# Attention on one Trainium2 core: one pool of seven PSUM banks, keys attended to in pairs of units, peaks and triangle on GpSimd

## What was changed

One pool of seven banks serves pieces, scores and transposes; the plan picks a bank for each. A bank holds one head's scores, so an exponential covers 512 columns instead of 1024. Probabilities have four buffers instead of two, and two units (at a block's end three, if their number is odd) are attended to one after the other. Splitting the maxima moves to GpSimd, and the triangle is no longer added to the scores by a matmul: GpSimd zeroes it in the probabilities. The loop is gone, all four groups are written out, the plan is made anew, and the second group's loads are issued ahead of the first store of maxima.

```diff
-            BLOCKS = 2 * NB
+            BLOCKS = NG * NB
+            GATHERED = 6
+            BANKS = (0, 1, 2, 3, 4, 5, 7)
+            DEEP = 4
+            TEAM = 2
...
-                self.probs = [[take(2, QB) for _ in range(2)] for _ in range(2)]
+                self.probs = [take(G, QB) for _ in range(self.DEEP)]
...
-            RING = (4, 5, 7)
-            LOOK = 3
...
+                plans = [self.lay_out(eager, ahead) for eager in (0, 60, 120, 200) for ahead in (1.3, 1.6, 2, 3)]
+                self.steps = min(plans, key=lambda x: x[0])[1]
+            def lay_out(self, eager, ahead):
+                cell, hop, drain = 1 / 2.4, 205, 240
...
+                while an < self.BLOCKS or wait_sums:
+                    could, bank = [], min(free, key=free.get)
+                    if wait_peaks:
+                        could.append((max(split[wait_peaks[0]], free[bank]), 0, "peaks"))
+                    if wait_sums:
+                        could.append((max(summed[wait_sums[0]], free[bank]), 1, "sums"))
+                    if pn < self.BLOCKS and (pn < NB or pn - NB in q_free) and (
+                            pn < 2 * NB or pn // NB - 2 in k_free) and (
+                            pn + pk / len(self.pieces[pn % NB]) < ahead + sn + (
+                                su / len(self.units[sn % NB]) if sn < self.BLOCKS else 0)):
+                        since = max(free[bank], q_free.get(pn - NB, 0.0), k_free.get(pn // NB - 2, 0.0))
+                        could.append((since, 2 + (vector > scalar), "piece"))
+                    if sn < self.BLOCKS and sn in landed and issued - attended < self.DEEP:
+                        could.append((max(landed[sn], free[bank]), 2 + (vector <= scalar), "score"))
+                    if an < self.BLOCKS:
+                        team = self.teams[an % NB][at]
+                        if all((an, u) in ready for u in team):
+                            since = max(ready[an, u] for u in team)
+                            if at == 0 and an:
+                                since = max(since, summed[an - 1])
+                            could.append((since, 4, "attend"))
+                    first = min(c[0] for c in could)
+                    since, _, what = min((c for c in could if c[0] <= max(first, tensor + eager)),
+                                         key=lambda c: c[1])
+                    tensor = max(tensor, since)
+                    if tiled != (what == "attend"):
+                        tensor, tiled = tensor + drain / 2, not tiled
...
+            def teams_of(self, b):
+                n = len(self.units[b])
+                firsts = list(range(0, n - n % self.TEAM, self.TEAM))
+                return [range(x, n if x == firsts[-1] else x + self.TEAM) for x in firsts]
...
+                def wait_bank(before):
+                    if before is not None:
+                        reader, number = before
+                        eng.wait_ge(self.ring_read if reader == "vector" else self.probs_ready, number + 1)
...
+                def score(n, u, j, bank, before):
+                    b, par = n % NB, n // NB % 2
+                    k0, r, _, q0, _ = self.units[b][u]
+                    if u == 0 and j == 0:
+                        eng.wait_ge(self.peaks_landed, 16 * (n + 1))
+                    wait_bank(before)
+                    eng.matmul(PS[0:r, bank, q0:QB], self.k[par][0:SCORE_ROWS, j, k0:k0 + r],
+                               self.q[b][0:SCORE_ROWS, j, q0:QB], start=True, stop=True).then_inc(self.scores_ready, 1)
...
-                            last = eng.matmul(PS[:, j, q0:q0 + P], identity16[:], mask_kq[:], start=False, stop=True)
...
+                def attend(n, team):
...
+                    for u in self.teams[b][team]:
+                        count = self.count(n, u)
+                        _, r, t, q0, masked = self.units[b][u]
                         if masked:
+                            eng.wait_ge(self.probs_masked, self.masked_before(n, u))
+                        else:
+                            eng.wait_ge(self.probs_ready, G * (count + 1))
+                        for j in range(G):
+                            last = eng.matmul(PS[VW * j:VW * (j + 1), self.GATHERED, q0:QB], self.v[par][0:r, t, j, :],
+                                              self.probs[count % self.DEEP][0:r, j, q0:QB],
+                                              start=(u == 0), stop=(u == len(self.units[b]) - 1))
+                        last.then_inc(self.probs_used, 1)
...
-                    eng.activation(self.probs[count % 2][pair][0:r, :, q0:QB], PS[0:r, 2 * pair:2 * pair + 2, q0:QB],
+                    if j == 0 and count >= self.DEEP:
+                        eng.wait_ge(self.probs_used, count - self.DEEP + 1)
+                    eng.wait_ge(self.scores_ready, G * count + j + 1)
+                    eng.activation(self.probs[count % self.DEEP][0:r, j, q0:QB], PS[0:r, bank, q0:QB],
                                    ACT.Exp).then_inc(self.probs_ready, 1)
...
-                    link(it, eng.tensor_copy(self.peak_parts[:, 0, :], self.peak[:, 0, :]))
-                    link(it, eng.tensor_tensor(self.peak[:, 1, :], self.peak[:, 0, :], self.peak_parts[:, 0, :],
-                                               ALU.subtract))
-                    link(it, eng.tensor_copy(self.peak_parts[:, 1, :], self.peak[:, 1, :]))
-                    eng.tensor_tensor(self.peak_parts[:, 2, :], self.peak[:, 1, :], self.peak_parts[:, 1, :],
-                                      ALU.subtract).then_inc(self.peaks_split, 1)
...
+                def find_peaks(n, r):
+                    b = n % NB
+                    eng.wait_ge(self.ring_read, r + 1)
                     if n:
+                        eng.wait_ge(self.peaks_split, n)
...
+                def split_peaks(n):
+                    eng.wait_ge(self.peaks_found, n + 1)
+                    if n:
+                        eng.wait_ge(self.ring_read, copied[n - 1] + 1)
+                    eng.tensor_copy(self.peak_parts[:, 0, :], self.peak[:, 0, :]).then_inc(self.peaks_chain, 1)
+                    eng.wait_ge(self.peaks_chain, 3 * n + 1)
+                    eng.tensor_tensor(self.peak[:, 1, :], self.peak[:, 0, :], self.peak_parts[:, 0, :],
+                                      ALU.subtract).then_inc(self.peaks_chain, 1)
+                    eng.wait_ge(self.peaks_chain, 3 * n + 2)
+                    eng.tensor_copy(self.peak_parts[:, 1, :], self.peak[:, 1, :]).then_inc(self.peaks_chain, 1)
+                    eng.wait_ge(self.peaks_chain, 3 * n + 3)
+                    eng.tensor_tensor(self.peak_parts[:, 2, :], self.peak[:, 1, :], self.peak_parts[:, 1, :],
+                                      ALU.subtract).then_inc(self.peaks_split, 1)
+                def mask(n, u):
+                    count = self.count(n, u)
+                    _, _, _, q0, _ = self.units[n % NB][u]
+                    square = self.probs[count % self.DEEP][:, :, q0:q0 + P]
+                    eng.wait_ge(self.probs_ready, G * (count + 1))
+                    eng.affine_select(square, square, pattern=[[0, G], [1, P]], compare_op=ALU.is_ge, fill=fill, base=0,
+                                      channel_multiplier=-1).then_inc(self.probs_masked, 1)
...
+                load_group(1)
+                for what, n, x, _ in self.steps:
...
+                        store_peaks(n)
+                    elif what == "score" and x == (len(self.units[b]) - 1, G - 1) and group + 1 < NG:
+                        eng.wait_ge(self.scores_ready, G * self.count(n + 1))
+                        load_queries(b, group + 1)
+                    elif what == "attend" and x == len(self.teams[b]) - 1 and b == NB - 1 and group + 2 < NG:
+                        eng.wait_ge(self.probs_used, self.attended_after(n))
+                        load_group(group + 2)
...
```

More of the change, by code:

```diff
@@ L608, in __init__ @@
                 self.attended = XN[:] if i != 1 else take(NT, D)
-                self.peaks = take(SPB * G, 8)
+                self.peaks = [take(SPB * G, 8) for _ in range(2)]
                 self.peak = take(3, SPB * G)
@@ L612, in __init__ @@
                 self.peak_rows = take(P, dt=BF16)
-                self.inverse = take(SPB, G)
+                self.inverse = [take(SPB, G) for _ in range(2)]
                 self.k_landed = [sem(f"{name}_k_landed{i}") for i in range(2)]
@@ L639, in plan @@
                 self.units = [self.units_of(b) for b in range(NB)]
[L641 to L679, removed]
-                    if what == "piece":
[L681 to L686, removed]
-                    elif what == "peaks":
-                        tensor = max(tensor, split + signal) + 60
-                        vector = max(vector, tensor + signal) + 300
-                        landed[n] = vector + 2500
-                    else:
[L692 to L708, removed]
-                        at += 1
```

(186 more changed lines are left out.)

204 lines of the change are left out of this document (96 added, 108 removed).

## What the kernel has to compute

```python
x = x + cross_attention(layernorm(x), ctx)            # keys: 1601 of the context
x = x + ffn0(layernorm(x))                            # causal self-attention (2048 keys), then 8 experts, 2 a row
x = x + attention1(layernorm(x), ctx)                 # keys: 1601 of the context and 2048 own, own ones causal
x = x + ffn1(layernorm(x))
# each attention, per head:
weights = softmax(q @ k.T * scale)                    # float32 accuracy; later keys masked
out = weights @ v
```

## The kernel as it stood

| what | value |
|---|---|
| median of the runs | 3349.0 us |
| span of the profiled execution | 3346.7 us |
| TensorE (PE) busy | 3010.8 us, 90% |
| VectorE (DVE) busy | 2271.8 us, 68% |
| ScalarE (ACT) busy | 1639.1 us, 49% |
| GpSimd (POOL) busy | 134.5 us, 4% |
| maxima of the pieces on VectorE (L950) | 1822.3 us in 3023 instructions |
| exponentials on ScalarE (L916) | 1348.9 us in 1472 instructions |
| attends on TensorE (L873) | 747.3 us in 5888 instructions |

### One profiled run, no edit

How to read it: one execution, slowest core, us unless ns; L and a number is a source line. 1 busy time by engine, 2 the same in 40 slices (tenths; PEclk the granted TensorE clock), 3 DMA queues, 4 the chain that set the end, 5 groups by cost and what they waited for, 6 DMA issues and landing times. The chain is left out here.

```text
span 3346.7 us, 55743 instructions
## 1 busy us (share of the span) xinstructions
PE 3010.8 (90%) x17420; PEld 1311.7 (39%) x17421; DVE 2271.8 (68%) x4315; ACT 1639.1 (49%) x2218; POOL 134.5 (4%) x113
## 2 busy tenths in 40 slices
PE   7699999998879999972999846999999999999997
PEld 4233323333433434451666522333333333333454
DVE  4688878885668878842222256888888788888523
ACT  3266666664325565540222130566666666666521
POOL 1000000001000000003000131000000000000000
PEclk8699999998969999985999975899999999999999
DMA  6411110101350220225001155200300300310100
GB/s 219 125 31 24 28 36 11 36 16 49 126 87 11 49 51 9 50 87 190 30 31 31 39 144 114 51 6 6 67 6 6 63 11 6 43 30 6 38 7 19
DMA packets 151308, 166.27 MB, mean 50 GB/s; under 512 B 17974, under 2 KB 128769, under 8 KB 150788
## 3 DMA queue, kind: packets, MB, share of 16 engines
q1 hardware_dynamic: 147972, 154.51, 19.0%
q0 software_dynamic: 3072, 8.39, 0.8%
HBM read 109.97 MB, written 52.24 MB: 48 GB/s over the span
## 5 line engine op out<-in xcount | busy, mean ns | idle before, releaser
L950 DVE TENSOR_REDUCE arena<-PS 128x1 f32<-128x512 f32 (+5 forms) x3023 | 1822.3, 663 | 302.9 <-PE PS L831 295.8
L916 ACT ACTIVATE arena<-PS 128x1024 f32<-128x1024 f32 (+4 forms) x1472 | 1348.9, 965 | 943.2 <-PE PS L854 698.7
L831 PE MATMUL PS<-arena 96*128 96x512 bf16 (+7 forms) x4188 | 1019.0, 332 | 78.0 <-DMA arena<-k_parts_own 54.3
L854 PE MATMUL PS<-arena 99*128 99x512 bf16 (+4 forms) x2944 | 800.9, 370 | 10.9 <-issue 10.9
L873 PE MATMUL PS<-arena 128*32 128x512 f32 (+4 forms) x5888 | 747.3, 580 | 1.2 <-ACT arena L916 1.2
L831 PEld LDWEIGHTS PS<-arena 96*128 96x128 bf16 x4188 | 317.0, 100 | 883.2 <-DVE arena L950 623.2
L854 PEld LDWEIGHTS PS<-arena 99*128 99x128 bf16 (+1 forms) x2944 | 282.4, 99 | 288.2 <-ACT arena L916 31.5
L873 PEld LDWEIGHTS PS<-arena 128*32 128x32 f32 (+1 forms) x5888 | 116.1, 108 | 245.6 <-issue 221.3
L1372 PE MATMUL PS<-arena 128*128 x624 | 203.2, 469 | 2.5 <-DVE arena L1559 2.5
L1429 ACT ACTIVATE arena<-PS 128x352 f32<-128x352 f32 x78 | 36.2, 464 | 329.6 <-PE PS L1372 329.6
L1567 DVE TENSOR_TENSOR arena<-PS,arena 128x352 f32<-128x352 f32 x78 | 40.9, 524 | 201.1 <-ACT arena L1429 201.1
(11 more groups left out here) (141 smaller groups left out, 1565.0 us busy)
## 6 DMA issues: line engine op xcount, KB each, us to landing
arena<-q_parts SPq DMA_DIRECT2D x360, 64.0 KB, 2.3
arena<-k_parts_own SPq DMA_DIRECT2D x60, 256.0 KB, 8.5
arena<-k_parts_ctx SPq DMA_DIRECT2D x60, 200.1 KB, 11.0
arena<-v_own SPq DMA_DIRECT2D x10, 1024.0 KB
q_parts<-arena SPq DMA_DIRECT2D x24, 384.0 KB, 2.6
v_own<-arena SPq DMA_DIRECT2D x32, 256.0 KB, 2.8
arena<-v_ctx SPq DMA_DIRECT2D x10, 768.0 KB
v_ctx<-arena SPq DMA_DIRECT2D x24, 256.0 KB, 3.0
```

What stands on the lines that cost most here:

```text
L831: last = eng.matmul(PS[:, self.ring_bank(r), at:at + w], lhs, rhs, start=(x == 0), stop=(x == len(todo) - 1))
L854: last = eng.matmul(PS[0:r, j, q0:QB], self.k[par][0:SCORE_ROWS, j, k0:k0 + r], self.q[b][0:SCORE_ROWS, j, q0:QB], start=True, stop=not ma ...
L916: eng.activation(self.probs[count % 2][pair][0:r, :, q0:QB], PS[0:r, 2 * pair:2 * pair + 2, q0:QB], ACT.Exp).then_inc(self.probs_ready, 1)
L950: eng.tensor_reduce(self.peaks[:, G * s + j:G * s + j + heads, c], PS[:, self.ring_bank(r), 0:width].rearrange("p (j k) -> p j k", j=heads ...
```

## Forecast, written ahead of the run

The prediction took TensorE to bound the attentions: 3349 us, less 123 for switches and triangle matmuls, plus 20 for hiccups and first peaks, less 10 for the loop's turn, gives 3236 us, range 3165 to 3315 us.

## On the chip

Change in run time: -5.5%.

The kernel takes 3161.7 us (median of four runs, 3159.55 to 3163.27) against 3348.97 us before; the ratio is 0.9447, 95% interval 0.9433 to 0.946.

The account below looks back on a forecast made before the run.

Parts of the forecast that it names:

- the loop's turn: In the attention stages: unrolling removes the turn of the loop, once for each stage, a further 10 us or so.
- TensorE is the wall in the attentions: In the three attention stages in full swing: TensorE busy 99.9 us of 100, VectorE 85 us, ScalarE 67 us.
- A unit passes every 2.84 us: In mid-attention: one unit of keys takes 2.84 us before the change and about 2.67 us after.
- Teams save 384 switches: TensorE's attends: 352 entries instead of 736, 384 fewer at 0.24 us for entering and leaving, 92 us saved.
- 20 us given back: Allowance for hiccups while TensorE attends to two units and for first peaks queued behind the second group's loads: 20 us.
- VectorE at 90%: In the attentions: VectorE's 2.43 us for a unit, less the peak splitting, fits under 2.67 us at about 90%.
- ScalarE at 84%: In the attentions: two 596 ns calls replace one of 1021 ns, raising ScalarE from 1.9 to 2.24 us a unit.
- the seven banks running dry: At each team: VectorE idles a fifth of its time, a unit takes 3.0 us, about 3450 us total; slower 0.11.
- The triangle's 512 matmuls: On TensorE in the attentions: 512 mask matmuls leave, at 0.06 us each when pipelined, 31 us saved.

## Review

### Why the prediction was wrong

The forecast was 3236 us (3165 to 3315); the kernel took 3161.7 us. The direction and what mainly bounds the attentions were right. Two terms of the sum were missing, and two were mis-sized, in opposite directions.

**The main cause, as measured.** Step by step from the kernel before, each on top of the last, in medians: writing the loop out took 25 us off; leaving out the 239 of 3023 pieces that the loop made and nobody used, 42 us; the new order with four buffers of probabilities, single-head exponentials, early loads and maxima split on GpSimd, 63 us; the common pool of seven banks, 13 us; taking the triangle off TensorE, 30 us; teams of two, 15 us. These are the 187 us, but for rounding. In another order the shares differ: with the teams first, they are worth 24 us and the triangle 20. By prices read from rows, TensorE's time without waits in the attentions fell by 174 us, from 2110 to 1936 us, its stops by net 6 us.

**The step that failed.** The sum took TensorE's work before the change as unbroken, since it was 99.9% busy in the rows, and as all of it needed. It therefore put at nothing the stops that the new plan and the common pool took away (63 and 13 us) and the unused pieces (42 us); the loop's turn it had 15 us too small. One error went the other way: the teams were to give 72 us net and gave 15. Without that cancelling, the forecast would have been 133 us too high instead of 75, so that it came this close is in part luck.

- *TensorE is the wall in the attentions, not VectorE.* Right in the main. Taking 143 us of work from VectorE, with the spare pieces, gave 42 us, against 57 us that TensorE streamed less. But taking 572 us more from VectorE, by maxima over half the columns, gave another 58 us: in the heads of the stages and behind teams VectorE did hold TensorE up.
- *A unit passes every 2.84 us, about 2.67 us afterwards.* The rows give 2.83 us, and 2.75 us afterwards.
- *Teams save 384 switches at 0.24 us, 92 us, with 20 us given back.* The price of a switch was right: rows give 0.10 us on the way in and 0.12 on the way out, and 376 switches fewer are then 87 us of TensorE's time. The give-back was not 20 but about 70 us: with teams of one the kernel took 3176.4 us, only 15 us more. The prediction said that VectorE at 90% and ScalarE at 84% would "fit" and named the seven banks running dry only as the way to a slower kernel; the banks did run dry, in part. By the trace, in the middle of the stages VectorE is busy 434 of the 557 us of attends with teams of two, 595 of 604 with teams of one; later in the batch TensorE waits for banks. Half the columns for VectorE took its share of those waits from 34 to 3 us and made the teams worth 36 us; ScalarE's share stayed (25, then 32 us). In those middles TensorE's clock was at 1.2 GHz for 31 us with teams of two, 6 us with teams of one and 3 us with teams of two and half the columns, so some of this gain is the clock.
- *The triangle's 512 matmuls are 31 us.* Right where TensorE hardly stops: 30 us in time with teams of one, 20 us with teams of two.
- *The turn of the loop, 10 us.* It was 25 us. At the three turns TensorE is idle for 3.4 to 3.8 us each, 11 us together; there the granted clock falls (0.53 from 2632 to 2639 us), and in the middle of the stages 10 us less at 1.2 GHz are worth at most 5 us; the rest isn't shown. The Trainium skill, "Runtime: NRT & Kernel Launch", Instruction fetch mechanics, says that a taken branch to a page outside the window stalls the fetch; the gaps put down to issue are compatible with it, but no run here separates the fetch from the rest of a turn.
- *Not in the sum: pieces that nobody uses, 42 us.* The code had it: the plan made jobs for twice a turn's blocks, so that the last turn prepared the first blocks of a turn that never comes. The table of groups after shows x2784 for x3023. A loop that prepares ahead pays its lead once more at the end.
- *Not in the sum: the new order and what came with it, 63 us.* The kernel before had 165 us of stops in the attentions that the prediction read as none but the loop's turn. One kind stands in the timeline: TensorE idle 2.5 us before it turned the maxima, as VectorE was still splitting them; such stops were 33 us before and 4 after. Another part is the clock: over this step TensorE's time at 1.2 GHz in the attentions fell from 199 to 134 us, worth at most 33 us; around that 2.5 us stop the granted clock was 0.57.
- *ScalarE at 84%.* It was 73%. The prediction added whole durations of 596 ns; back to back, calls start 0.48 us apart, as these rows of the kernel after have it, from two windows on one run of calls (two calls more, 0.95 us more):

```profile
2442.62 4.54 ACT L902 ACTIVATE arena<-PS 128x512 f32<-128x512 f32 x9
...
2441.66 5.49 ACT L902 ACTIVATE arena<-PS 128x512 f32<-128x512 f32 x11
```

The Trainium skill, "ScalarE: Activation LUTs", What ACT_TABLE_LOAD costs, says that neighbouring calls overlap by about 93 ns; here it is some 120 ns (596 less 477, the median distance of two starts), so the measurement decides.

The price of a switch is what the Trainium skill, "TensorEngine Tiling (Array Packing)", Key Properties, calls a drain on a change of tiling mode; the trace agrees, with 0.10 us more on the way in and 0.12 us on the way out.

What stays open: how the 63 us divide between the new order, the buffers, the exponentials, the early loads and GpSimd's splitting; how much of each gain is shorter waits and how much the clock that stays up with them; and whether ScalarE's pace or the order of scores makes the 32 us of waits for it.

### What to carry to other kernels

Count instructions by group before and after, and read the plan for work that nobody uses: a software pipeline in a hardware loop repeats its lead at the end. Judge the engine that sets the pace by its start-to-start distances, not by its busy share, since pipelined rows hide its stops, and read the granted clock at each stop. Larger batches on that engine save their switches only as far as the buffers carry the other engines through a batch; multiply the batch's length by their rates before counting the gain.

### What the runs showed of the hardware

A unit's attend, four heads of 32 columns in float32, shows as eight matmul rows in two sets of four: the rows of a set start 7 ns apart and run side by side, and a set of 512 columns takes 0.43 us. GpSimd zeroes the triangle of four heads, 128 x 512 words, in 0.635 us, 128 times, and with teams of two that moved the end by 20 us against 30 us of matmuls saved. One turn of a hardware loop idles TensorE for 3.4 to 3.8 us, about twice the 1.9 us that a whole team of two is attended to in. At TensorE's 2.5 us stop before the turned maxima (2282.5 to 2285.3 us) and at the three turns of the loop the granted clock fell to 0.50 for 3 to 7 us, and in the heads of the attentions it was 0.50 for 149 of 155 us before and 123 of 144 us after.
